# Local attention: the sums of squares go to the keys' PSUM bank, and are clamped from there

## The chip, the cores and the metric

The kernel runs on one core of one Trainium2 chip. The metric is the device time of one execution in microseconds (us); the time before is the median of three runs. The core has five engines that run their own instruction streams and meet only at semaphores: PE (TensorE), DVE (VectorE), ACT (ScalarE), POOL (GpSimd) and SP (SyncE, which issues the DMAs here).

## The reference, cut to what matters

Input x is 8 sequences of 1024 tokens with 128 channels. Two blocks follow one another, each with a residual: a causal attention with one head of 128, and a block of two layers of local attention and feed-forward. The change lies in the second block, in the norm of the queries and keys:

```
for l in range(2):
    h = shift_token(x)                       # half of the channels from the token before
    q, k, v = split(h @ wqkv[l], 3)          # 8 heads of 64 each
    q = q / clip(norm(q), 1e-12) * q_scale   # norm over the 64 of a head
    k = k / clip(norm(k), 1e-12) * k_scale
    q, k = rotary_xpos(q, k)                 # t*cos*scale + rotate_half(t)*sin*scale
    o = local_attention(q, k, v)             # windows of 64, own window and the one before
    x = x + o @ wo[l]
    x = x + feed_forward(layernorm(shift_token(x)))
```

## The kernel before, in words

The span has four parts: the first attention (to about 260 us), local attention and feed-forward of layer 0, the same of layer 1, and the last norm. Local attention of a layer is a software pipeline over 64 tiles of 128 tokens (8192 tokens). Every engine has a function `slot(t)` written out by hand, and calls it for t from -2 or -1 to 65; in one slot it works on up to five tiles that are at different stages. The order of the work of each engine is the order of the calls in its `slot`; nothing is scheduled by a planner. Counters are semaphores named S["..."], and G is the tile's number over both layers.

The way of the keys of one tile, with lines:

- PE `xt` (L1138) transposes the shifted tokens to PSUM bank 6. ACT `h_evac` (L552) copies them to hT_hi, DVE `h_low` (L862) makes the low part hT_lo.
- PE `qkv(t, n)` (L1140 to L1154, matmuls L1049 to L1051) projects: n = 1 writes the keys to PSUM bank 1, n = 0 the queries to bank 0, n = 2 the values to bank 2. Each is three matmuls of 512 columns. In slot t the keys and queries are those of tile t+2, the values those of tile t.
- ACT `square` (L559) squares bank 1 (keys) and bank 0 (queries) into `sq` in SBUF.
- DVE `rotate(t, 1)` (L880) multiplies bank 1 with the tables of the rotary embedding, both terms in one instruction of 1024 elements, into `terms`. It ends with the semaphore k_rot. `rotate(t, 0)` does so for the queries (q_rot).
- DVE `sumsq` (L863 to L872), next on DVE: one reduction over the 64 of each head, from `sq` to the 16 columns of `ss` (L870, semaphore ss_sum), and one clamp of `ss` at 1e-24 in place (L872, tensor_scalar with max, semaphore ss_ok). The clamp waits for ss_sum.
- POOL `q_added`, `k_added` (both L419) add the two terms of the rotation; `inverse_norms` (L441) raises `ss` to the power -0.5 into `rr`; `k_normed` (L449) multiplies the keys with it. DVE `q_normed` (L891) does so for the queries.
- PE turns queries and keys (L1160, L1170), `wscores` (L1212, L1221) makes the scores in banks 3 and 4, DVE `rowmax` (L896) takes their maxima, ACT `exps` (L576) the exponentials, DVE `probs_norm` (L905, L907) divides, PE turns the probabilities (L1181), `values` (L1198), `project` (L1227), DVE `residual` (L914) adds to ys.

The order on DVE in a slot is: rotate queries of tile t, h_low of t+1, probs_norm of t-2 (L905, L907, L905, L907), rotate keys of t+1, sumsq of t+1, rowmax (L896), q_normed (L891), rowmax (L896), residual (L914). In slot 1 `ff_weights` (L856, L858) follows. The order on POOL is: q_added of tile t-1, k_added of t, inverse_norms of t, k_normed of t. inverse_norms waits for ss_ok of its tile and for q_ok, which L891 of the tile before gives, since `rr` has one buffer.

PE may write the keys of the next tile to bank 1 as soon as L880 has read those of the last (k_rot); ACT's square has read them before, since L880 waits for it. Bank 1 has 512 columns; the keys fill all of them.

Of the kernel before, what the change touches and what calls it, by code (L numbers as in the profile page):

```python
# [12 lines left out]
HEADS = 8  # L13
DH = 64
# [12 lines left out]
NORM_MIN2 = 1e-24  # L27
# [10 lines left out]
def build_program(nc, x, W, b, wqkv, q_scale, k_scale, wo, ln_g, ln_b, w1, b1, w2, b2, xpos, out):  # L38
# [4 lines left out]
    ALU, ACT, AX = mybir.AluOpType, mybir.ActivationFunctionType, mybir.AxisListType  # L43
    mm, tr = nc.tensor.matmul, nc.tensor.transpose

    with ExitStack() as ctx:
        def sb(name, shape, dt=f32):
            return ctx.enter_context(nc.sbuf_tensor(name, shape, dt))

        def sem(name):  # L50
            return ctx.enter_context(nc.semaphore(name))
# [20 lines left out]
        def part(*shape):  # L72
            n = 1
            for s in shape:
                n *= s
            v = region[:, used[0]:used[0] + n]
            used[0] += n
            assert used[0] <= REGION, used[0]
            if len(shape) == 2:
                v = v.rearrange("p (a b) -> p a b", a=shape[0])  # L80
            if len(shape) == 3:
                v = v.rearrange("p (a b c) -> p a b c", a=shape[0], b=shape[1])
            return v
# [36 lines left out]
        sq = part(2 * INNER)  # L120
        terms = part(2, 2, INNER)
        rsum = part(2 * INNER)
        k_rot = part(INNER)
# [8 lines left out]
        ss = sb("ss", [P, 2, 2 * HEADS])  # L132
# [35 lines left out]
        def bank(n, cols=BANK, off=0):  # L168
            return PS[:, n * BANK + off:n * BANK + off + cols]
# [12 lines left out]
        S = {n: sem(n) for n in names}  # L182
# [476 lines left out]
        def _(dve):  # L659
            V = nc.vector  # L660
# [189 lines left out]
            for l in range(0, DEPTH):  # L850
# [13 lines left out]
                def sumsq(t):  # L864
                    G = l * TILES + t
                    dve.wait_ge(S["q_sq"], G + 1)
                    dve.wait_ge(S["k_sq"], G + 1)
                    if G >= 2:
                        dve.wait_ge(S["rr_ok"], G - 1)
                    V.tensor_reduce(ss[:, t % 2, :], sq.rearrange("p (h d) -> p h d", d=DH), AX.X, ALU.add).then_inc(S["ss_sum"], 1)  # L870
                    dve.wait_ge(S["ss_sum"], G + 1)
                    V.tensor_scalar(ss[:, t % 2, :], ss[:, t % 2, :], NORM_MIN2, None, ALU.max).then_inc(S["ss_ok"], 1)  # L872

                def rotate(t, s):

# [43 lines left out]
                def slot(t):  # L919
                    if here(t):  # L920
                        rotate(t, 0)
                    if here(t + 1):
                        h_low(t + 1)
                    if here(t - 2):
                        probs_norm(t - 2, 0)
                        probs_norm(t - 2, 1)
                    if t == TILES + 1:
                        group_norm(0, 0)
                    if here(t + 1):
                        rotate(t + 1, 1)  # L930
                        sumsq(t + 1)
                    if here(t - 1):
                        rowmax(t - 1, 0)
                    if here(t):
                        q_normed(t)
                    if here(t - 1):
                        rowmax(t - 1, 1)
                    if here(t - 3):
                        residual(t - 3)
                    if t == 1:  # L940
                        ff_weights()
                    if t == TILES - 1:
                        group_stats(0, 0)
# [103 lines left out]
        def _(pe):  # L1047
            def three_passes(o, a_hi, a_lo, b_hi, b_lo):
                mm(o, a_hi, b_hi, start=True, stop=False)  # L1049
                mm(o, a_hi, b_lo, start=False, stop=False)  # L1050
                return mm(o, a_lo, b_hi, start=False, stop=True)  # L1051
# [78 lines left out]
            for l in range(0, DEPTH):  # L1130
# [9 lines left out]
                def qkv(t, n):  # L1140
                    G, u = l * TILES + t, t % 2
                    if n < 2:
                        pe.wait_ge(S["h_t"], G + 1)
                        if G:
                            pe.wait_ge(S["k_rot" if n else "q_rot"], G)
                    elif t >= 2:
                        pe.wait_ge(S["pt_ok"], 2 * (G - 1))
                    elif t:
                        pe.wait_ge(S["v_ok"], G)
                    c = slice(n * INNER, (n + 1) * INNER)  # L1150
                    three_passes(bank(n), hT_hi[:, u, :], hT_lo[:, u, :], w_qkv_hi[:, c], w_qkv_lo[:, c]).then_inc(S[("q_ps", "k_ps", "v_ps")[n]], 1)
# [81 lines left out]
                def slot(t):  # L1233
                    if here(t - 3):
                        project(t - 3)
                    if here(t + 2):
                        xt(t + 2)
                        if t == -2:
                            pe.wait_ge(S["stream"], 2 * l + 1)
                    if here(t):  # L1240
                        qkv(t, 2)
                        turn_q(t)
                    if here(t - 2):
                        values(t - 2)
                    if here(t + 2):
                        qkv(t + 2, 1)
                        qkv(t + 2, 0)
                    if here(t - 1):
                        turn_probs(t - 1, 0)
                    if here(t):  # L1250
                        wscores(t)
                    if here(t + 1):
                        turn_k(t + 1)
                    if here(t - 1):
                        turn_probs(t - 1, 1)
# [102 lines left out]
```

## Time and profile before

| | |
|---|---|
| median of the runs | 1624.48 us (1622.97 to 1625.3) |
| the profiled execution, its own time | 1624.95 us |
| its span in the trace | 1622.9 us |
| mean granted clock of TensorE | 0.966 |
| PE busy | 1463.7 us (90%) |
| DVE busy | 1386.8 us (85%) |
| ACT busy | 1216.4 us (75%) |
| POOL busy | 998.7 us (62%) |

The busy time of PE counts overlapping matmuls as one, and its ends are modelled. The span is shorter than the execution's own time by 2.05 us, which lies before the first and after the last instruction. On DVE an instruction is shown to start some 0.09 us before the one before it ends, when it waits for nothing: durations of neighbours overlap by so much, and what an instruction takes of the engine's time is read from its start to the start of the next.

### The profile page before, as it was taken

To read this page: it belongs to the slowest core of one execution; us is meant where nothing else is said; L and a number is where in the kernel's file an instruction comes from. 1 tells how busy PE (TensorE), PEld (TensorE's weight loads), DVE (VectorE), ACT (ScalarE), POOL (GpSimd) and SP (SyncE) were. 2 spreads that over 40 slices of the span, in tenths; PEclk is the share of its full clock that TensorE was granted. 3 is DMA by queue.
4 is the path that set the end of the run, shared out by engine and by line. 5 is a ranking of instruction groups with operands and counts; after the bars stand their busy time and mean duration, and the time that the engine had idled before them with its cause. 6 is when DMAs were issued, how large, how long until landed. Compare 5 with 4: busy or idle time off the path is not lost.

```text
span 1622.9 us, 44245 instructions
## 1 busy us (share of the span) xinstructions
PE 1463.7 (90%) x15904; PEld 1189.2 (73%) x15904; DVE 1386.8 (85%) x3317; ACT 1216.4 (75%) x3797; POOL 998.7 (62%) x910
## 2 busy tenths in 40 slices
PE   5999994999999999999699889999999999969990
PEld 3777763788888888787588768888888888857880
DVE  4787766999999999999477789999999999956776
ACT  3676662899999999999444379999999999964446
POOL 4343445788888887888111278887888888731117
PEclk9999997999999999999899999999999999989995
DMA  5000001111111221111112111211111211111113
GB/s 161 6 1 1 1 1 26 41 43 43 44 43 43 46 46 43 43 44 38 40 33 69 25 34 44 46 45 43 43 43 43 46 44 44 41 40 33 34 50 104
DMA packets 126935, 67.25 MB, mean 41 GB/s; under 512 B 89940, under 2 KB 109824, under 8 KB 126720
## 3 DMA queue, kind: packets, MB, share of 16 engines
q1 hardware_dynamic: 126720, 64.42, 17.0%
q8 instruction: 130, 2.13, 0.6%
q14 instruction: 85, 0.70, 0.1%
HBM read 10.10 MB, written 4.19 MB: 9 GB/s over the span
## 4 chain that ended last, share of the span: by engine, by line
PE 39%; DVE 35%; issue 16%; ACT 7%; POOL 2%; DMA 0%; ACTq 0%; POOLq 0%; SPq 0%; DVEq 0%
DVE wnegmax L896 10%; DVE ss L870 9%; DVE region L880 9%; PE PS L1049 7%; PE PS L1296 5%; PE PS L1051 5%; PE PS L1050 5%; ACT region L559 5%; PE PS L1114 5%; PE PS L1087 4%; PE PS L1102 2%; PE PS L1070 2%; DVE region L891 2%; DVE hT_lo L862 2%; DVE ys L914 2%
## 5 line engine op out<-in xcount | busy, mean ns | idle before, releaser
L441 POOL TENSOR_TENSOR rr<-ss,half_neg 128x16 f32<-128x16 f32 x128 | 372.6, 2911 | 172.3 <-DVE region L891 172.0
L576 ACT ACTIVATE region<-PS,wnegmax 128x128 f32<-128x128 f32 x1024 | 365.2, 383 | 16.3 <-DVE wnegmax L896 2.7
L419 POOL TENSOR_TENSOR region<-region 128x512 f32<-128x512 f32 x256 | 322.9, 1282 | 28.0 <-DVE region L880 27.9
L880 DVE TENSOR_TENSOR region<-PS,tab 128x1024 f32<-128x1024 f32 x256 | 312.0, 1219 | 29.1 <-ACT region L559 15.3
L576 ACT ACTIVATION_READ_ACCUMULATOR region<-PS,wnegmax 128x1 f32 x1024 | 226.9, 222 | 0.0
L1049 PE MATMUL PS<-w_qkv_hi,hT_hi 128*128 128x512 f32 x384 | 178.6, 465 | 27.4 <-DVE hT_lo L862 15.5
L559 ACT ACTIVATE region<-PS 128x512 f32<-128x512 f32 x256 | 153.9, 601 | 53.2 <-PE PS L1051 53.1
L907 DVE TENSOR_TENSOR region<-region,PS 128x512 f32<-128x512 f32 x256 | 175.7, 686 | 8.8
L896 DVE TENSOR_REDUCE wnegmax<-PS 128x4 f32<-128x512 f32 x256 | 173.6, 679 | 8.8 <-PE PS L1221 8.8
L1181 PE MATMUL PS<-ident,region 128*128 128x128 f32 x1024 | 156.3, 276 | 19.9 <-DVE region L907 18.1
L591 ACT ACTIVATE region<-PS 128x512 f32<-128x512 f32 x256 | 156.3, 610 | 22.1 <-PE PS L1181 22.1
L1198 PEld LDWEIGHTS PS<-region 128*64 128x64 f32 x4096 | 133.4, 138 | 47.9 <-issue 46.0
L1198 PE MATMUL PS<-region 128*64 128x64 f32 x4096 | 147.5, 224 | 21.6 <-DVE ys L914 20.2
L637 ACT ACTIVATE region<-PS,b 128x512 f32<-128x512 f32 (+1 forms) x96 | 65.9, 687 | 130.8 <-PE PS L1051 130.8
L870 DVE TENSOR_REDUCE ss<-region 128x16 f32<-128x1024 f32 x128 | 154.8, 1209 | 0.3
L1051 PE MATMUL PS<-w_qkv_hi,hT_lo 128*128 128x512 f32 x384 | 153.8, 401 | 0.0
L1050 PE MATMUL PS<-w_qkv_lo,hT_hi 128*128 128x512 f32 x384 | 153.8, 400 | 0.0
L1181 PEld LDWEIGHTS PS<-ident,region 128*128 128x128 f32 x1024 | 124.8, 142 | 38.4 <-DVE region L907 21.0
L378 POOL TENSOR_TENSOR frs<-fmv,eps 128x4 f32<-128x4 f32 x32 | 6.4, 201 | 231.0 <-DVE fmv L674 231.0
L1227 PE MATMUL PS<-w_o,region 128*128 128x128 f32 x1024 | 137.0, 277 | 4.2 <-ACT region L595 4.2
L449 POOL TENSOR_TENSOR region<-region,rr 128x512 f32<-128x512 f32 x128 | 133.6, 1044 | 10.0
L1221 PE MATMUL PS<-region 64*64 64x128 f32 x4096 | 135.5, 272 | 0.0
(126 smaller groups left out, 3365.5 us busy)
## 6 DMA issues: line engine op xcount, KB each, us to landing
region<-region SPq DMA_DIRECT2D x254, 128.0 KB, 2.3
xs<-in_L_attn_x SPq DMA_DIRECT2D x8, 512.0 KB, 3.9
region<-ys SPq DMA_DIRECT2D x128, 32.0 KB, 1.7
region<-ys SPq DMA_DIRECT2D x32, 128.0 KB
out<-region SPq DMA_DIRECT2D x8, 512.0 KB, 3.2
region<-ys SPq DMA_DIRECT2D x128, 28.0 KB, 1.8
region<-ys SPq DMA_DIRECT2D x32, 112.0 KB
w_qkv<-in_L_ffn_wqkv SPq DMA_DIRECT2D x3, 768.0 KB, 4.4
```

Source lines behind the costliest of these rows:

```text
L419: return pool.tensor_tensor(halves(rsum[:, s * INNER:(s + 1) * INNER]), halves(terms[:, s, 0, :]), halves(terms[:, s, 1, :])[:, :, ::-1, : ...
L441: pool.tensor_tensor(rr[:], ss[:, t % 2, :], half_neg[:], ALU.pow).then_inc(S["rr_ok"], 1)
L559: A(sq[:, s * INNER:(s + 1) * INNER], bank(s), ACT.Square).then_inc(S["k_sq" if s else "q_sq"], 1)
L576: last = A(wprob[:, r, g, :], bank(3 + r, P, g * P), ACT.Exp, bias=wnegmax[:, h:h + 1], accum_out=wrowsum[:, u, 4 * r + g:4 * r + g + 1])
L870: V.tensor_reduce(ss[:, t % 2, :], sq.rearrange("p (h d) -> p h d", d=DH), AX.X, ALU.add).then_inc(S["ss_sum"], 1)
L880: V.tensor_tensor(terms[:, s].rearrange("p a (h d) -> p a h d", d=DH), bank(s).rearrange("p (h d) -> p h d", d=DH).unsqueeze(1).broadcast_ ...
L896: V.tensor_reduce(wnegmax[:].rearrange("p (g r) -> p r g", r=2)[:, r, :], bank(3 + r).rearrange("p (g c) -> p g c", c=P), AX.X, ALU.max, n ...
L1049: mm(o, a_hi, b_hi, start=True, stop=False)
L1050: mm(o, a_hi, b_lo, start=False, stop=False)
L1051: return mm(o, a_lo, b_hi, start=False, stop=True)
L1181: last = tr(bank(turned[r], P, g * P), wprob[:, r, g, :], ident[:])
L1198: last = mm(bank(7, P, g * P)[rows, q], keys, wpT[:, r, g, q], start=True, stop=True)
```

## The change

The reduction writes its 16 columns to the first 16 columns of PSUM bank 1 (the keys' bank) in place of `ss`, and the clamp reads them there and writes `ss` in SBUF. DVE therefore waits for k_rot of the same tile ahead of the reduction, which is the end of its own instruction before (L880, which reads the bank). PE's projection of the next keys to bank 1 waits for ss_ok, the end of the clamp, where it waited for k_rot.

```
@@ -865,11 +865,12 @@ def sumsq(t):            # DVE
                     G = l * TILES + t
                     dve.wait_ge(S["q_sq"], G + 1)
                     dve.wait_ge(S["k_sq"], G + 1)
+                    dve.wait_ge(S["k_rot"], G + 1)
                     if G >= 2:
                         dve.wait_ge(S["rr_ok"], G - 1)
-                    V.tensor_reduce(ss[:, t % 2, :], sq.rearrange("p (h d) -> p h d", d=DH), AX.X, ALU.add).then_inc(S["ss_sum"], 1)
+                    V.tensor_reduce(bank(1, 2 * HEADS), sq.rearrange("p (h d) -> p h d", d=DH), AX.X, ALU.add).then_inc(S["ss_sum"], 1)
                     dve.wait_ge(S["ss_sum"], G + 1)
-                    V.tensor_scalar(ss[:, t % 2, :], ss[:, t % 2, :], NORM_MIN2, None, ALU.max).then_inc(S["ss_ok"], 1)
+                    V.tensor_scalar(ss[:, t % 2, :], bank(1, 2 * HEADS), NORM_MIN2, None, ALU.max).then_inc(S["ss_ok"], 1)
@@ -1142,7 +1143,7 @@ def qkv(t, n):           # PE
                     if n < 2:
                         pe.wait_ge(S["h_t"], G + 1)
                         if G:
-                            pe.wait_ge(S["k_rot" if n else "q_rot"], G)
+                            pe.wait_ge(S["ss_ok" if n else "q_rot"], G)
```

## Rows read from the trace of the kernel before

**Rows 1.** The page: the chain that ended last, shares by line
```profile
DVE wnegmax L896 10%; DVE ss L870 9%; DVE region L880 9%; PE PS L1049 7%; PE PS L1296 5%; PE PS L1051 5%; PE PS L1050 5%; ACT region L559 5%; PE PS L1114 5%; PE PS L1087 4%; PE PS L1102 2%; PE PS L1070 2%; DVE region L891 2%; DVE hT_lo L862
```
**Rows 2.** Timeline, one slot: start, length (us), engine, line, operation, tiles, count
```profile
...
703.87 0.67 DVE L891 TENSOR_TENSOR region<-region,rr 128x512 f32<-128x512 f32 x1
...
704.69 2.91 POOL L441 TENSOR_TENSOR rr<-ss,half_neg 128x16 f32<-128x16 f32 x1 [1.37 <-DVE region L891]
...
706.39 0.28 DVE L862 TENSOR_TENSOR hT_lo<-PS,hT_hi 128x128 fp32r<-128x128 f32 x1
...
706.72 0.19 PEld L1049 LDWEIGHTS PS<-w_qkv_hi,hT_hi 128*128 128x128 f32 x1 [0.23 <-DVE hT_lo L862]
...
707.62 0.69 DVE L907 TENSOR_TENSOR region<-region,PS 128x512 f32<-128x512 f32 x1
707.67 1.04 POOL L449 TENSOR_TENSOR region<-region,rr 128x512 f32<-128x512 f32 x1
...
707.78 0.60 ACT L559 ACTIVATE region<-PS 128x512 f32<-128x512 f32 x1 [0.24 <-PE PS L1051]
...
708.41 1.23 DVE L880 TENSOR_TENSOR region<-PS,tab 128x1024 f32<-128x1024 f32 x1
708.67 2.52 POOL L419 TENSOR_TENSOR region<-region 128x512 f32<-128x512 f32 x2
...
709.55 1.21 DVE L870 TENSOR_REDUCE ss<-region 128x16 f32<-128x1024 f32 x1
...
710.80 0.43 DVE L872 TENSOR_SCALAR ss<-ss 128x16 f32<-128x16 f32 x1
...
711.14 0.68 DVE L896 TENSOR_REDUCE wnegmax<-PS 128x4 f32<-128x512 f32 x1
...
711.74 0.68 DVE L891 TENSOR_TENSOR region<-region,rr 128x512 f32<-128x512 f32 x1
```
**Rows 3.** Line L872 alone: durations ns min/median/max, first and last start
```profile
L872 DVE TENSOR_SCALAR ss<-ss x128: 175/429/1217, 269.0 to 1426.0; 128x16 f32<-128x16 f32 x128
```
**Rows 4.** Timeline of DVE, first tiles of layer 0 (columns as rows 2)
```profile
...
269.02 0.17 DVE L872 TENSOR_SCALAR ss<-ss 128x16 f32<-128x16 f32 x1
269.11 1.22 DVE L880 TENSOR_TENSOR region<-PS,tab 128x1024 f32<-128x1024 f32 x1
...
281.87 1.22 DVE L872 TENSOR_SCALAR ss<-ss 128x16 f32<-128x16 f32 x1
...
284.80 0.50 DVE L856 CAST w_hi<-w 128x682 fp32r<-128x682 f32 x1
285.33 0.87 DVE L858 TENSOR_TENSOR w_lo<-w,w_hi 128x682 fp32r<-128x682 f32 x1
```
**Rows 5.** Timeline of POOL, the same stretch
```profile
...
280.54 2.51 POOL L419 TENSOR_TENSOR region<-region 128x512 f32<-128x512 f32 x2
```
**Rows 6.** Timeline of DVE around one late tile of layer 1
```profile
...
1197.62 0.23 DVE L872 TENSOR_SCALAR ss<-ss 128x16 f32<-128x16 f32 x1
1197.76 0.68 DVE L896 TENSOR_REDUCE wnegmax<-PS 128x4 f32<-128x512 f32 x1
...
1205.30 0.43 DVE L872 TENSOR_SCALAR ss<-ss 128x16 f32<-128x16 f32 x1
```
**Rows 7.** Groups by line and shape: busy us, mean ns; idle before
```profile
...
L870 DVE TENSOR_REDUCE ss<-region 128x16 f32<-128x1024 f32 x128 | 154.8, 1209 | 0.3
...
L872 DVE TENSOR_SCALAR ss<-ss 128x16 f32<-128x16 f32 x128 | 54.7, 428 | 4.4
...
L905 DVE RECIPROCAL PS<-wrowsum 128x4 f32<-128x4 f32 x256 | 44.8, 175 | 2.7 <-ACT region L576 2.7
...
L783 DVE RECIPROCAL rinv<-rowsum 128x1 f32<-128x1 f32 x64 | 9.3, 145 | 11.9 <-ACT region L506 11.9
...
L731 DVE TENSOR_REDUCE negmax<-PS 128x1 f32<-128x1024 f32 x8 | 9.8, 1225 | 13.0 <-PE PS L1089 13.0
```
**Rows 8.** Timeline of DVE, end of local attention: a wait for its own last instruction
```profile
...
801.25 0.06 DVE L665 MEMSET carrier<- 128x1 f32 x1 [0.21 <-DVE ys L914]
```
**Rows 9.** Who waited for whom from 700 to 760 us: total, times, longest
```profile
...
POOL rr L441 <- DVE region L891: 11.0, 8, 1.4
PEld PS L1198 <- issue: 2.6, 7, 0.4
ACT region L587 <- PE PS L1170: 2.5, 8, 0.3
ACT region L559 <- PE PS L1051: 2.0, 8, 0.3
PEld PS L1049 <- DVE hT_lo L862: 1.6, 7, 0.2
```
**Rows 10.** Windows: busy PE, PEld, DVE, ACT, POOL; then clock, DMA share, GB/s
```profile
308.91:765.96 457.05, 442.49 (x5919) 369.05 (x5918) 444.22 (x755) 417.96 (x1451) 373.11 (x233) 1.00 0.19 44
968.73:1197.62 228.89, 221.42 (x2963) 184.61 (x2962) 222.19 (x378) 209.24 (x726) 186.87 (x117) 1.00 0.20 44
```

More of the change, by code:

```diff
@@ L867, in sumsq @@
                     dve.wait_ge(S["k_sq"], G + 1)
+                    dve.wait_ge(S["k_rot"], G + 1)
                     if G >= 2:
                         dve.wait_ge(S["rr_ok"], G - 1)
-                    V.tensor_reduce(ss[:, t % 2, :], sq.rearrange("p (h d) -> p h d", d=DH), AX.X, ALU.add).then_inc(S["ss_sum"], 1)
+                    V.tensor_reduce(bank(1, 2 * HEADS), sq.rearrange("p (h d) -> p h d", d=DH), AX.X, ALU.add).then_inc(S["ss_sum"], 1)
                     dve.wait_ge(S["ss_sum"], G + 1)
-                    V.tensor_scalar(ss[:, t % 2, :], ss[:, t % 2, :], NORM_MIN2, None, ALU.max).then_inc(S["ss_ok"], 1)
+                    V.tensor_scalar(ss[:, t % 2, :], bank(1, 2 * HEADS), NORM_MIN2, None, ALU.max).then_inc(S["ss_ok"], 1)
                 def rotate(t, s):
@@ L1144, in qkv @@
                         if G:
-                            pe.wait_ge(S["k_rot" if n else "q_rot"], G)
+                            pe.wait_ge(S["ss_ok" if n else "q_rot"], G)
                     elif t >= 2:
```

## The prediction

> **What bounds the kernel now.** I read the page's chain first: its largest shares are instructions of local attention, and DVE's L896, L870 and L880 lead [rows 1]. So I went to the regular stretch of layer 0. From the first to the last regular clamp, at 308.91 and 765.96 us, lie 58 slots in 457.05 us: 7.88 us each, at a full granted clock, with DVE (444.22) and PE (442.49) busy nearly throughout [rows 10]. In layer 1, 29 slots lie in 228.89 us: 7.89 each [rows 10].
>
> The timeline of one slot shows what closes the loop [rows 2]. DVE's L862 ends at 706.67 and PE's key projection starts at 706.72; ACT squares the keys at 707.78; L880 starts at 708.41 as the square ends; then L870, L872, L896, L891 and the rest of DVE's work follow without idle time until the next L862. That is one loop: DVE, PE, ACT, DVE.
>
> One link of it is odd. The clamp L872 has 16 columns, and takes 0.43 us at 710.80. Its least duration is 175 ns, its median 429, its largest 1217 [rows 3]. The length is explained by where POOL stands. At 710.80 POOL is in its two additions L419, which end at 708.67 + 2.52 = 711.19; the clamp ends at 711.23. At 281.87 the clamp takes 1.22 us and ends at 283.09 [rows 4]; POOL's L419 pair ends at 280.54 + 2.51 = 283.05 [rows 5]. So the clamp, SBUF to SBUF, is held until POOL's addition is done and ends 0.04 us behind it. Of the engine's time it takes 0.34 us (710.80 to 711.14), where an unheld one takes 0.09 (269.02 to 269.11) [rows 2, 4]. A quarter of a microsecond per slot is lost in it.
>
> This makes a second loop, which the chain of waits can't name, since no semaphore is in it: POOL's L419 ends, the clamp ends, L896, L891 (ends 712.42), then POOL's L441, L449, L419 twice. From the end of L891 to the end of the L419 pair are 6.65 us (703.87 + 0.67 = 704.54 to 711.19), from there to the end of L891 1.23: together 7.88, the period [rows 2]. The first loop has 0.25 us of slack, and all of it sits in the held clamp.
>
> **The change part by part.**
>
> *The clamp reads PSUM.* Is it still held? Three kinds of DVE instruction run beside the same POOL work at full speed: L880 (one input in PSUM, 708.41) under L419, L870 (SBUF to SBUF reduction, 709.55) wholly under L419, and L907 (one input in PSUM, 707.62) under L449 [rows 2]; L870's mean is 1209 ns over all 128 [rows 7]. No row shows a DVE instruction with its one tensor input in PSUM that waits for POOL. I take it as free. The gain if so: all 128 clamps take 54.7 us [rows 7]; unheld they take 128 x 0.175 = 22.4. The hold is 32.3 us in all, the largest part 0.25 in each of some 117 regular slots, and 1.04 in each of the third tiles of the layers. Bounds: 0 (still held) and 32.3.
>
> What no row can show, how an instruction is held, the Trainium skill tells in "SBUF — State Buffer", section "Who interferes with whom": DVE and GpSimd share a second pair of SBUF ports as an exclusive lock, and tensor_scalar takes it when it runs in a two-port mode, which needs source and destination in SBUF. By that rule a clamp from PSUM can't be held, and the first rival below falls away; the sum is the same.
>
> *What the clamp costs by itself from PSUM.* The nearest pair of rows is a reduction of 1024 elements from PSUM, 1225 ns (L731), against L870's 1209 from SBUF: 0.016 us [rows 7]. If the clamp now does its 16 elements at one per cycle and did two before, that is 8 elements more; L870's 1209 ns for 1024 elements give at most 1.18 ns each, so 0.009. I take 0.024 us, x128 = 3.1 us. Bounds 0 and 0.065.
>
> *The reduction writes PSUM.* L905 writes four reciprocals to PSUM in 175 ns, L783 one to SBUF in 145 [rows 7]; three more elements of a slow operation are in the difference, so PSUM as a destination costs between 0 and 0.03 us. I take 0.
>
> *DVE waits for k_rot.* Before, L870 starts 1.14 us after L880, 0.09 before its end. With the wait it can start only when L880 has ended. What a wait for DVE's own last instruction costs after its end: L870 ends at 710.76 and L872, which waits for it, starts at 710.80 [rows 2]; L856 ends at 285.30, L858 starts at 285.33 [rows 4]. So 0.035 us. Together 0.09 + 0.035 = 0.12 us per tile, x128 = 15.4 us. It is fully on the first loop; nothing hides it, as DVE is never idle there. The dearest row for such a wait is 0.21 us after L914, where other semaphore instructions stand between [rows 8]: then 0.09 + 0.21 = 0.30 per tile, 38 us. The lower bound is 0, if the lost overlap is only how the trace draws it. I take the near rows.
>
> Queued behind the waiting reduction are the clamp, L896, L891 and all that follows on DVE, so ACT's exponentials, POOL's L441 and PE's projections all move by the same amount; that is the loop counted above. ACT's next square also waits for ss_sum, but starts 5 us later.
>
> *PE waits for ss_ok.* PE's key projection starts at 706.72, when hT_lo is there [rows 2]. The clamp of the tile before ended one slot before 711.23, at 703.35: 3.3 us earlier. It is not luck: on DVE `sumsq` of tile t comes before `h_low` of tile t+1, and the projection waits for h_low anyway, in every slot and at both layer starts. The new wait costs 0; were the cover gone it would cost L870 and L872, 1.6 us per slot. The number of PE's waits doesn't change.
>
> *The sum.* -32.3 + 15.4 + 3.1 = -13.8 us. The regular slot becomes 7.88 - 0.25 + 0.12 + 0.024 = 7.77 us.
>
> *What is late next.* The trace holds a slot in which the clamp was nearly free: at 1197.62 it takes 0.14 us of the engine, 0.20 less than usual, and the next clamp starts 7.68 us later [rows 6]. The DVE, PE, ACT loop therefore runs at 7.68 - 0.05 = 7.63 when nothing is held, which agrees with 7.88 - 0.25, and nothing else is in its way for a slot. For POOL, L441 waits 1.37 us per slot for L891 (11.0 us in 8) and could follow a period of 6.65 us; k_added starts 0.3 us after L880's end and is not late. PE has 0.2 us before the keys and 0.35 before the values, ACT 0.25 before the squares and 0.3 before L587 [rows 9]. The gain of 0.11 fits into each. L891 reads two SBUF tensors, but starts 0.55 us after POOL's additions end, and still 0.4 after.
>
> The profiled execution took 1624.95 us (span 1622.9 and 2.05 around it). 1624.95 - 13.8 = 1611.2. The median of the runs is 0.5 lower than the profiled one, so I give 1611.
>
> **The rivals.**
>
> 1. *The clamp is still held by POOL.* For it: the destination is SBUF still. Against it: the three kinds above. Then the wait and the PSUM read disappear under the hold: the clamp would start at 0.12 later, 710.92, and end at 711.23 as before, since POOL's end sets it. The period stays 7.88; only the few early tiles without a hold pay some 0.1 each. Time 1624.5 to 1625. Chance 0.11.
>
> 2. *Slower: the wait costs as in rows 8.* Place: between L880 and L870 in each slot; price 0.30 us, against 0.25 regained and 0.024 for PSUM: +0.07 per regular slot, and over all 128 tiles -32.3 + 38.4 + 3.1 = +9 us, 1634. It decides as soon as wait and PSUM costs together pass 0.25 us per tile. For it: several waits stand before the reduction, and one comes after k_rot. Against it: L880 itself has a second wait behind the one that ends last, and starts 0.03 after the square's end (707.78 + 0.60 to 708.41). Chance 0.07.
>
> 3. *A PSUM source costs a fixed surcharge on each instruction, large for a small one.* 0.065 us in place of 0.016: 0.05 x 128 = 6.3 us less gain, 1617. The clamp's own length would be about 0.25 us. The pair L731 and L870 speaks against it, though for reductions only. Chance 0.09. The Trainium skill says so in "VectorE: DVE Perf Modes", section on the TRN2 errata: 120 cycles fixed from PSUM, 58 from SBUF; by its 62 cycles at 0.96 GHz the estimate is that 0.065, and the trace's 16 ns does not agree.
>
> 4. *Another loop closes at more than 7.77 us, or the wait costs nothing in truth.* These are the edges of the forecast: with half the gain 1618, with a free wait 1596. The first needs a slack in rows 9 to be false, the second needs the drawn overlap to be none. Half of the third tiles' gain (1 us) could also stay unused.
>
> **How the numbers follow.** Forecast with its edges (1605 to 1618): 0.73. Rival 1: 0.11, rival 2: 0.07, rival 3: 0.09. Likeliest time 1611. The range 1604 to 1621 holds the forecast and rival 3; it leaves out rival 1, rival 2 and a thin edge below. A difference under 0.2% (3.2 us) can't be told from none for this kernel. Faster by more than that: forecast and rival 3, 0.81; within 0.2%: rival 1 and a little of a shrunken gain, 0.12; slower: 0.07.
>
> **What would show it.** Right: the clamp's duration falls from a median of 429 ns to about 0.19 to 0.20 and no longer ends with POOL's L419; L870 starts 1.26 us after L880 (was 1.14) and keeps about 1.21 us; the slot is 7.77 us; POOL's wait before L441 shrinks from 1.37 to 1.26 or so; PE's key projection still waits for hT_lo and never for the clamp. Wrong: a clamp that still ends with L419 (rival 1), L870 starting 1.4 us after L880 (rival 2), a clamp of 0.25 us (rival 3), or longer waits on PE or ACT before L896 (another loop).

## The result and the profile after

The changed kernel is slower: 1635.21 us median (1633.08 to 1636.52, 6 runs) against 1624.48 before (1622.97 to 1625.75, also 6 runs). The ratio is 1.0065, 95% interval 1.0052 to 1.0078. Run again later beside the kernel before on one chip it gave 1.0064 (1.0051 to 1.0078). The profiled execution took 1634.38 us, its span is 1632.3 us, 9.4 more than before.

The timeline of DVE for one regular slot of the changed kernel (start, length, engine, line, operation, tiles; lines from 868 on are one further down than before; in the experiments they shift by none to two) answers to [rows 2]:

```profile
703.54 1.23 DVE L881 TENSOR_TENSOR region<-PS,tab 128x1024 f32<-128x1024 f32 x1
...
704.97 1.23 DVE L871 TENSOR_REDUCE PS<-region 128x16 f32<-128x1024 f32 x1 [0.21 <-DVE region L881]
...
706.23 0.17 DVE L873 TENSOR_SCALAR ss<-PS 128x16 f32<-128x16 f32 x1
...
706.33 0.68 DVE L897 TENSOR_REDUCE wnegmax<-PS 128x4 f32<-128x512 f32 x1
...
711.48 1.23 DVE L881 TENSOR_TENSOR region<-PS,tab 128x1024 f32<-128x1024 f32 x1
```

and POOL's in the same slot:

```profile
703.79 2.53 POOL L419 TENSOR_TENSOR region<-region 128x512 f32<-128x512 f32 x2
707.75 2.91 POOL L441 TENSOR_TENSOR rr<-ss,half_neg 128x16 f32<-128x16 f32 x1 [1.43 <-DVE region L892]
```

Lines L871 and L873 over all tiles (durations ns min/median/max), the answer to [rows 3]:

```profile
L871 DVE TENSOR_REDUCE PS<-region x128: 1227/1228/1229, 267.4 to 1434.4; 128x16 f32<-128x1024 f32 x128
```
```profile
L873 DVE TENSOR_SCALAR ss<-PS x128: 174/175/176, 268.7 to 1435.7; 128x16 f32<-128x16 f32 x128
```

The waits of the whole run, and of PE for its key projection:

```profile
DVE PS L871 <- DVE region L881: 26.3, 123, 0.6
```
```profile
  DVE hT_lo L862: 58.0, 130
```

Three things are to be seen. The clamp is 174 to 176 ns in every tile, and takes 0.10 us of the engine (706.23 to 706.33) where it took 0.34. The reduction starts 1.43 us after L881, where it started 1.14 after: L881 ends at 704.77, and 0.20 us pass before the reduction starts. The table of waits now has a line for this that was not there, L871 waiting for L881, 26.3 us in 123 tiles. And PE's projection waits only for hT_lo, as before; the clamp is not among its releasers.

The clamp's 175 ns don't by themselves show that a PSUM source frees it. It starts at 706.23, and POOL's additions end at 706.32: a clamp held until 0.04 us after them would end at 706.36, ahead of the 706.40 at which this one ends unheld. In the kernel before, 125 of the 128 clamps start early enough for a hold to show, and all 125 end 0.03 to 0.04 us behind the additions; in the changed kernel only three do. The third tile of layer 0 is one of the three, and its clamp is short; e1 below has 121 such tiles:

```profile
281.74 0.17 DVE L873 TENSOR_SCALAR ss<-PS 128x16 f32<-128x16 f32 x1
```
```profile
280.11 2.51 POOL L419 TENSOR_TENSOR region<-region 128x512 f32<-128x512 f32 x2
```

The five engines do not meet only at semaphores, then, as the section on the chip has it: in the kernel before, POOL's additions hold a DVE instruction with no semaphore between them.

A slot is now 7.95 us: the reductions at 315.21 and 752.64 stand 55 slots apart. Per slot: +0.29 (wait), -0.24 (clamp), +0.02 (the reduction takes 1228 ns in place of 1209), together +0.07; times 118 regular slots (59 in each layer) that is +8 us of the 9.4 of the span.

### The profile page after: what moved, and what is told of

Same layout as the page of the kernel before. It is cut to its first block, busy times and chain, and to the rows that moved or that the text cites. A ratio compares the mean times of both kernels' runs of the same rounds, so it can differ in the third digit from the quotient of the medians.

```text
span 1632.3 us, 44371 instructions
## 1 busy us (share of the span) xinstructions
PE 1466.9 (90%) x15904; PEld 1183.3 (72%) x15904; DVE 1368.7 (84%) x3317; ACT 1214.9 (74%) x3797; POOL 999.7 (61%) x910
## 4 chain that ended last, share of the span: by engine, by line
DVE 44%; PE 39%; issue 7%; ACT 7%; POOL 2%; DVEq 1%; ACTq 0%; POOLq 0%
DVE region L881 18%; DVE wnegmax L897 10%; DVE PS L871 9%; PE PS L1050 7%; PE PS L1297 5%; PE PS L1052 5%; PE PS L1051 5%; ACT region L559 5%; PE PS L1115 5%; PE PS L1088 4%; PE PS L1103 2%; PE PS L1071 2%; DVE hT_lo L862 2%; DVE ys L915 2%; DVE region L892 1%
## 5 line engine op out<-in xcount | busy, mean ns | idle before, releaser
L441 POOL TENSOR_TENSOR rr<-ss,half_neg 128x16 f32<-128x16 f32 x128 | 372.7, 2912 | 181.5 <-DVE region L892 180.8
L881 DVE TENSOR_TENSOR region<-PS,tab 128x1024 f32<-128x1024 f32 x256 | 312.9, 1222 | 29.6 <-ACT region L559 15.5
L871 DVE TENSOR_REDUCE PS<-region 128x16 f32<-128x1024 f32 x128 | 157.2, 1228 | 27.2 <-DVE region L881 26.3
```

The lines of the kernel that those rows point to most:

```text
L441: pool.tensor_tensor(rr[:], ss[:, t % 2, :], half_neg[:], ALU.pow).then_inc(S["rr_ok"], 1)
L871: V.tensor_reduce(bank(1, 2 * HEADS), sq.rearrange("p (h d) -> p h d", d=DH), AX.X, ALU.add).then_inc(S["ss_sum"], 1)
L881: V.tensor_tensor(terms[:, s].rearrange("p a (h d) -> p a h d", d=DH), bank(s).rearrange("p (h d) -> p h d", d=DH).unsqueeze(1).broadcast_ ...
```

## The experiments

```
before:   WAIT[rr_ok, k_sq]                 REDUCE carries q_sq
after:    WAIT[k_rot]  WAIT[rr_ok, k_sq]    REDUCE carries q_sq
e1:       WAIT[k_sq]   WAIT[rr_ok, q_sq]    REDUCE carries k_rot
e2:       WAIT[rr_ok, k_rot]                REDUCE carries q_sq
e3:       as after
e8:       as e1
e7:       WAIT[rr_ok, q_sq]                 REDUCE carries k_rot
clamp:                                      CLAMP carries ss_sum
L880:     WAIT[k_sum]                       ROTATE carries k_sq
```

So in the changed kernel the wait that is met last stands foremost, with another wait instruction and the reduction behind it. Theory A: the 0.20 us is the time from its release through what stands behind it. Rival B: it is what DVE needs to see the end of its own long instruction, whoever waits.

**e1: the wait carried by the reduction**

```
+                    dve.wait_ge(S["k_rot"], G + 1)
                     dve.wait_ge(S["q_sq"], G + 1)
                     dve.wait_ge(S["k_sq"], G + 1)
-                    dve.wait_ge(S["k_rot"], G + 1)
```

> The changed kernel with one line moved: DVE's wait for k_rot stands first of the four waits ahead of the reduction, so the built program lets the reduction itself carry it; the other three go to two wait instructions ahead of it, and all of them are met early. Theory A (the 0.20 us after L881's end is the time from the release of a wait that stands in an instruction of its own, through the wait instructions and the start of the reduction behind it): the reduction starts about 0.035 us after L881's end, as the clamp does after the reduction, the slot is 7.95 - 0.17 = 7.78 us and the time 1635 - 128 x 0.17 = 1613. Rival B (the 0.20 us is what DVE needs to see the end of its own 1024-element instruction, whoever waits): the gap stays 0.20, time 1635. Rival C (the gap goes, but another loop holds the slot near 7.9 us): 1625 to 1630.

Measured: 1611.43 us, ratio 0.9916 (0.9902 to 0.9929). DVE's timeline:

```profile
708.43 1.23 DVE L881 TENSOR_TENSOR region<-PS,tab 128x1024 f32<-128x1024 f32 x1
709.69 1.23 DVE L871 TENSOR_REDUCE PS<-region 128x16 f32<-128x1024 f32 x1
710.95 0.17 DVE L873 TENSOR_SCALAR ss<-PS 128x16 f32<-128x16 f32 x1
711.04 0.68 DVE L897 TENSOR_REDUCE wnegmax<-PS 128x4 f32<-128x512 f32 x1
```
```profile
708.70 2.51 POOL L419 TENSOR_TENSOR region<-region 128x512 f32<-128x512 f32 x2
```

From L881 to the reduction 1.26 us, 0.03 after its end; the slot is 7.77 us (57 slots in 442.73 us). The same waits in another order are worth 1.5% of the time. Theory A holds, rivals B and C fall.

Here the clamp from PSUM is also seen to be free: it ends at 711.12, 0.09 us before POOL's additions do (711.21).

**e2: one wait instruction behind the release**

```
                     dve.wait_ge(S["q_sq"], G + 1)
-                    dve.wait_ge(S["k_sq"], G + 1)
                     dve.wait_ge(S["k_rot"], G + 1)
```

> The changed kernel without the wait for k_sq, which k_rot implies. Then k_rot and rr_ok share one wait instruction ahead of the reduction, and the reduction carries q_sq: one wait instruction less behind the release. Theory A: each costs some 0.06 us, the gap after L881's end is 0.14 us as in the first two tiles of the changed kernel, time 1635 - 128 x 0.06 = 1627. Rival B: the gap stays 0.20, time 1635. A gap of 0.035 would say that the wait instruction itself costs nothing.

Measured: 1621.36 us, ratio 0.9977 (0.9968 to 0.9986).

```profile
707.26 1.22 DVE L880 TENSOR_TENSOR region<-PS,tab 128x1024 f32<-128x1024 f32 x1
708.58 1.23 DVE L870 TENSOR_REDUCE PS<-region 128x16 f32<-128x1024 f32 x1
```

The gap is 0.10 us, not 0.14 as expected, and the time 6 us below what I gave. The direction is theory A's, its step was mis-sized: carried 0.03, in the one wait instruction 0.10, with a second behind it 0.20. The 0.14 came from tiles in which ACT's square of the queries, for which the reduction also waits, ends 0.02 us after L881; that may be why it was too high, and no run tests it.

**e3: the wait alone, sums and clamp in SBUF**

```
                     dve.wait_ge(S["k_sq"], G + 1)
+                    dve.wait_ge(S["k_rot"], G + 1)
                     if G >= 2:
```

> The kernel before with DVE's wait for k_rot added as the change has it, sums and clamp in SBUF as before, PE's wait as before. The clamp is then still held by POOL. The reduction starts 0.29 us later, the clamp at 11.09 in place of 10.80 of the slot, POOL's additions end at 11.19: the hold hides most of the wait. The DVE, PE, ACT loop is 7.63 + 0.29 = 7.92 us, POOL's 7.88. Expected slot 7.92 us, time 1624.5 + 117 x 0.04 = 1629. If the wait were paid in full beside the hold (the hold not being set by POOL's end): 7.88 + 0.29, 1658. If it were hidden wholly: 1625.

Measured: 1633.03 us, ratio 1.0052 (1.0039 to 1.0064).

```profile
702.85 1.23 DVE L881 TENSOR_TENSOR region<-PS,tab 128x1024 f32<-128x1024 f32 x1
704.28 1.22 DVE L871 TENSOR_REDUCE ss<-region 128x16 f32<-128x1024 f32 x1 [0.21 <-DVE region L881]
705.54 0.17 DVE L873 TENSOR_SCALAR ss<-ss 128x16 f32<-128x16 f32 x1
```
```profile
703.11 2.52 POOL L419 TENSOR_TENSOR region<-region 128x512 f32<-128x512 f32 x2
```

The clamp, SBUF to SBUF as before, is not lengthened: the wait has moved it to 705.54, and POOL's additions end at 705.63, so that a hold until 705.67 would be over before the clamp is (705.71). Three early clamps that do stand well under the additions take 232, 360 and 671 ns; the rest take 174 to 177. The slot is 7.94 us (55 in 436.63), where the sum gave 7.92, and the time is 4 us above the 1629 that I gave. This field is within 0.0013 of the changed kernel: once the wait costs 0.29 us, it alone moves the clamp out of POOL's way, and where the sums lie hardly matters.

**e4: PE's wait alone**

```
-                            pe.wait_ge(S["k_rot" if n else "q_rot"], G)
+                            pe.wait_ge(S["ss_ok" if n else "q_rot"], G)
```

> The kernel before with only PE's part of the change: the projection of the next keys waits for ss_ok and no more for k_rot. It is covered, since it waits for h_low, which stands behind the clamp on DVE: 1624.5, no difference. Rival: the end of the clamp comes late to PE: a wait of PE on the clamp shows, and the time rises by 0.05 us or more in each of 128 tiles, 1631 or more.

Measured: 1625.36 us, ratio 1.0003 (0.9994 to 1.0012). What PE's L1049 waited for:

```profile
  DVE hT_lo L862: 57.7, 131
```

The same 57.7 us as in the kernel before, where this line reads the same. PE's wait for the clamp costs nothing.

**e8: the wait carried, sums and clamp in SBUF**

```
+                    dve.wait_ge(S["k_rot"], G + 1)
                     dve.wait_ge(S["q_sq"], G + 1)
```

> The kernel before, sums and clamp in SBUF, with DVE's wait for k_rot added as the first wait, so the reduction carries it. It fills the fourth field of a table: (sums in SBUF or PSUM) by (wait in its own instruction or carried). Theory: the reduction starts 0.12 us later, the clamp 10.92 in place of 10.80 of the slot and still ends with POOL's additions at 11.23; the hold hides the wait, the slot stays 7.88 and the time 1624.5 to 1625.5. The clamp shrinks to about 0.31 us. Rival (hold and wait add up): 7.88 + 0.12, 1640.

Measured: 1625.26 us, ratio 1.0003 (0.9994 to 1.0011).

```profile
707.54 1.23 DVE L881 TENSOR_TENSOR region<-PS,tab 128x1024 f32<-128x1024 f32 x1
708.80 1.22 DVE L871 TENSOR_REDUCE ss<-region 128x16 f32<-128x1024 f32 x1
710.06 0.31 DVE L873 TENSOR_SCALAR ss<-ss 128x16 f32<-128x16 f32 x1
```
```profile
707.80 2.53 POOL L419 TENSOR_TENSOR region<-region 128x512 f32<-128x512 f32 x2
```

The reduction starts 0.12 us later, the clamp is that much shorter, and ends at 710.37, 0.04 behind POOL's end at 710.33. Slot 7.88. The hold hides the wait.

**e9: the changed kernel again**

> The changed kernel again, unaltered, for a ratio on the same chip as the other field of the table: 1.0065 of before (1.0052 to 1.0078), 1635. The reduction starts 1.43 us after L881, the clamp takes 0.175 us, the slot is 7.95 us.

Measured: 1634.82 us, ratio 1.0064 (1.0051 to 1.0078). It closes the table of ratios and slots. (Sums in PSUM without the wait were not run: nothing in the program would then put the write behind L880's reads of the bank.)

| | no wait | wait carried | wait in its own instruction |
|---|---|---|---|
| sums and clamp in SBUF | 1, 7.88 us | 1.0003, 7.88 us (e8) | 1.0052, 7.94 us (e3) |
| sums in PSUM | not run | 0.9916, 7.77 us (e1) | 1.0064, 7.95 us (the change) |

With the wait in its own instruction the move to PSUM buys nothing: the wait has already taken the clamp out of POOL's way. With the wait carried it is worth 0.9%.

**e7: e1 with one wait less**

e1 without `dve.wait_ge(S["k_sq"], G + 1)`: one wait instruction ahead of the reduction in place of two.

> The kernel with the carried wait (e1) without the wait for k_sq, which k_rot implies: one wait instruction ahead of the reduction in place of two, both met long before. If wait instructions that are met early cost nothing, the time is that of e1 (0.9916 of before, 1611 to 1612). If each costs its 0.06 to 0.1 us also when met early: 0.9916 less 128 x 0.06, 1604.

Measured: 1609.18 us, ratio 0.9908 (0.9891 to 0.9924); e1's was 0.9916 (0.9902 to 0.9929). The intervals overlap widely: a wait instruction that is met before the engine comes to it costs nothing that can be seen here. The slot is e1's, 7.77 us.

**e6: the hold taken away without PSUM and without a wait**

```
-                    V.tensor_reduce(ss[:, t % 2, :], sq..., AX.X, ALU.add).then_inc(S["ss_sum"], 1)
+                    V.tensor_reduce(pair[:, t % 2, :, 0], sq..., AX.X, ALU.add).then_inc(S["ss_sum"], 1)
                     dve.wait_ge(S["ss_sum"], G + 1)
-                    V.tensor_scalar(ss[:, t % 2, :], ss[:, t % 2, :], NORM_MIN2, None, ALU.max).then_inc(S["ss_ok"], 1)
+                    V.tensor_reduce(ss[:, t % 2, :], pair[:, t % 2], AX.X, ALU.max).then_inc(S["ss_ok"], 1)
```

`pair` is 128 x 2 x 16 x 2 in SBUF, filled once with 1e-24.

> The kernel before, sums and clamp in SBUF, no added wait; only the form of the clamp differs: the sums go to every second column of a small tile whose other columns hold 1e-24, and the clamp is a reduction by max over pairs (32 elements in, 16 out). The reduction of 1024 elements was never held by POOL. Theory (the hold belongs to the tensor_scalar form from SBUF to SBUF, and it costs 0.25 us per slot): the clamp takes 0.18 to 0.2 us, the slot is 7.63 to 7.67 us and the time 1625 - 128 x 0.23 = 1596. Rival B (every short instruction of DVE from SBUF to SBUF is held, whatever its form): clamp 0.43 us, 1625. Rival C (another loop, PE or ACT, holds the slot above 7.7 us): 1603 or more.

Measured: 1594.52 us, ratio 0.9815 (0.9801 to 0.983). The clamp's group (busy us, mean ns) and the timeline:

```profile
L874 DVE TENSOR_REDUCE ss<-pair 128x16 f32<-128x32 f32 x128 | 23.8, 186 | 4.4
```
```profile
704.37 1.23 DVE L882 TENSOR_TENSOR region<-PS,tab 128x1024 f32<-128x1024 f32 x1
705.51 1.21 DVE L872 TENSOR_REDUCE pair<-region 128x16 f32<-128x1024 f32 x1
706.76 0.19 DVE L874 TENSOR_REDUCE ss<-pair 128x16 f32<-128x32 f32 x1
```
```profile
704.64 2.52 POOL L421 TENSOR_TENSOR region<-region 128x512 f32<-128x512 f32 x2
```

The clamp stands at 706.76 under POOL's additions, which last to 707.16, from SBUF to SBUF, and takes 0.19 us. The hold does not come with every short instruction from SBUF to SBUF, nor with writing the tile `ss`. The edit changes two things at once, though: the form is no longer tensor_scalar, and the clamp no longer works in place. No run has a tensor_scalar from one SBUF tile to another under POOL's additions, so that the form alone decides is not shown. The slot is 7.64 us (57 in 435.72), the 7.63 to 7.67 expected.

**e5: the clamp on POOL**

```
+                    pool.tensor_scalar(ss[:, t % 2, :], ss[:, t % 2, :], NORM_MIN2, None, ALU.max).then_inc(S["ss_sum"], 1)
+                    pool.wait_ge(S["ss_sum"], G + 1)       # ahead of the power
-                    V.tensor_scalar(ss[:, t % 2, :], ss[:, t % 2, :], NORM_MIN2, None, ALU.max).then_inc(S["ss_ok"], 1)
```

The reduction gives ss_ok, which ACT's square waits for too.

> The kernel before with the clamp on POOL (tensor_scalar with max, in place, just ahead of the power) and none on DVE; ACT's square waits for the reduction as before. DVE gives from one reduction to rowmax 1.12 us in place of 1.58, so the DVE, PE, ACT loop falls from 7.88 by 0.46 to 7.42; PE alone needs some 7.3, ACT alone some 7.5 us per slot. POOL adds an instruction of perhaps 0.3 us to 6.65 and has 1.2 us. Expected slot 7.5 us, time 1625 - 120 x 0.38 = 1580. Rival B: POOL's clamp is long, 1 us or more, and the loop over POOL closes at 7.9 us or more: 1625 or slower. Rival C: PE or ACT stop it at 7.7: 1604.

Measured: 1576.21 us, ratio 0.9701 (0.9687 to 0.9716), the fastest of all. POOL's clamp, and two reductions 7.48 us apart:

```profile
L439 POOL TENSOR_SCALAR ss<-ss 128x16 f32<-128x16 f32 x128 | 34.2, 267 | 0.0
```
```profile
703.47 1.21 DVE L872 TENSOR_REDUCE ss<-region 128x16 f32<-128x1024 f32 x1
704.59 0.68 DVE L896 TENSOR_REDUCE wnegmax<-PS 128x4 f32<-128x512 f32 x1
...
710.95 1.21 DVE L872 TENSOR_REDUCE ss<-region 128x16 f32<-128x1024 f32 x1
```

POOL's idle time before the power falls from 172.0 us to 92.3, and DVE now waits for ACT's square at times. The clamp wasn't worth a place on DVE: POOL's 0.27 us for it are less than POOL's wait in each slot, and DVE gives up both the clamp and its hold.

## Why the prediction was wrong

**The loops, right.** The slot of the kernel before is closed through POOL by a hold that no semaphore shows; the DVE, PE, ACT loop without it takes 7.63 us. e6 ran at 7.64, e8 showed that what is added ahead of the hold is hidden, and 7.77 us, the slot that I gave for the change, is what e1 measured.

**The clamp from PSUM, right.** -0.24 us per slot against the -0.25 given. That the PSUM source does it is shown by e1, where the clamp ends before POOL's additions. In the changed kernel the wait alone would have done it too, since e3's clamp from SBUF takes the same 0.17 us in its place; the gain that I gave to PSUM was there to be had only with a cheap wait. The Trainium skill, "SBUF — State Buffer", section "Who interferes with whom", says that tensor_scalar takes the ports it shares with GpSimd in a two-port mode, and in "VectorE: DVE Perf Modes", section "Why PSUM operands drop a tier", that this mode is closed to a PSUM operand; e1's trace agrees. Rival 1 fell. It described e8 (slot 7.88, 1625.26 us), a kernel that I had not in mind.

**PSUM's own price, too high.** I gave 0.024 us for the source. The clamp takes 175 ns from PSUM and took 175 at least from SBUF [rows 3], so nothing. The 62 cycles by which the fixed costs of a PSUM and an SBUF source differ in the Trainium skill, "VectorE: DVE Perf Modes", section on the TRN2 errata, are not in this duration either: it is 175 ns from both. Rival 3 fell. As a destination PSUM costs at most 0.01: the reduction takes 1228 ns there, 1220 in e3 and e8 into SBUF behind a wait for k_rot, 1209 without the wait.

**PE's wait, right.** 0, as e4 shows.

**The wait on DVE, the step that failed.** "I take the near rows", 0.12 us per tile, is where it went wrong: it is 0.29, which is the 0.30 of rival 2, and rival 2's 1634 is the time that came. It had a chance of 0.07. The near rows (L870 to L872, L856 to L858) were of instructions with a single wait, which they carry. I also held against rival 2 that L880 has "a second wait behind the one that ends last" and starts at once. That was read from the order in the code. In the built program it is the other way round: k_sum stands ahead, and k_sq, which ends last, is carried. The row that was like the new wait was [rows 8]: there too the wait for DVE's own last instruction stands in an instruction of its own (one that also increments a semaphore), and 0.21 us pass. I had set it aside as the dearest. e1 moves the one line of the wait and gets the predicted 1611; in it the reduction starts 1.26 us after L881 and POOL waits 1.26 us before L441, both as forecast.

With the measured terms the sum is -32.3 (hold) + 128 x 0.29 + 128 x 0.02 = +7.4 us; the median moved by 10.7. The traces differ by 9.4 and show where: the 118 regular slots take 929.7 us before and 938.7 after, +8.9; the first four slots of the two layers add 1.0; the rest of the span takes 0.5 less. Of the 8.9, some 8.2 are the terms above, and 0.7 are two tiles in which the gap is 0.56 us in place of 0.20, the same two in e3 and in the repeat; no run shows why. One of them:

```profile
633.49 1.23 DVE L871 TENSOR_REDUCE PS<-region 128x16 f32<-128x1024 f32 x1 [0.56 <-DVE region L881]
```

Between the 9.4 of the traces and the 10.7 of the medians lies 1.3 us, and repeats of the changed kernel span 3.4.

## What to carry to other kernels

Before pricing an added wait, find out which wait the instruction carries. The one that is met last should be that one (here: first in the code); in an instruction of its own with another behind it, it cost 0.17 us more per slot, and turned a gain of 0.8% into a loss of 0.6%. A short DVE instruction whose length changes and whose end follows the end of a POOL instruction is a sign of a hold; here another form for it (e6, 1594.52 us) or another engine (e5, 1576.21) was worth more than moving its operands (e1, 1611.43). And a wait that is hidden in such a hold is free only until the hold goes: e8 pays nothing for it (7.88 us with and without), while e1's slot is 7.77 us beside the 7.64 of e6, which has neither hold nor wait.

## What the runs showed of the hardware

- From the end of a DVE instruction to the start of the next that waits for it: 0.03 us where the waiting instruction carries the wait (e1, e8), 0.10 where the wait stands in a wait instruction right ahead of it (e2), 0.20 where one more wait instruction stands between (changed kernel, e3). Wait instructions that are met early cost nothing visible (e7).
- A tensor_scalar in place on 16 columns in SBUF takes 175 ns when nothing holds it, and up to 1217 ns under POOL's additions, behind whose end it ends by 0.03 to 0.04 us. From PSUM it takes 174 to 176 ns under them (e1). A reduction by pairs that writes the same tile takes 186 (e6). A tensor_tensor with both inputs in SBUF can be held too: in the second tile of the changed kernel L892 took 1.13 us, while POOL's additions ran to 275.43, and in the third 0.74; in the other 126 tiles it took 0.68 or 0.69:

```profile
274.84 1.13 DVE L892 TENSOR_TENSOR region<-region,rr 128x512 f32<-128x512 f32 x1
```
```profile
272.93 2.50 POOL L419 TENSOR_TENSOR region<-region 128x512 f32<-128x512 f32 x2
```

- POOL clamps 128x16 in 267 ns, and its power of the same tile takes 2911.
